# Two blocks of matmuls change places in a software-pipelined matmul loop

## The chip, the cores and the metric

The kernel runs on 1 core of a Trainium2 chip. A core has TensorE (PE, matmuls; PEld is its weight load), VectorE (DVE), ScalarE (ACT), GpSimd (POOL) and SyncE (SP, which here only issues transfers). The metric is the device time of one execution in microseconds, from start to end; lower is better.

## What is computed

One layer of a vision model on 64 images of 14 x 14 positions with 512 channels, 12,544 tokens in all:

```
xn  = layer_norm(x)
u,v = silu(xn @ Wu + bu), silu(xn @ Wv + bv)      # 1024 channels each
y   = toeplitz_conv_2d(v, rel_kernel(mlp))        # per channel, over 14 x 14 positions
x1  = x + (u * y) @ Wo + bo
t   = layer_norm(x1)                              # per token
ll  = haar low band of t over pairs of tokens and of channels, interpolated to 512 channels
h   = gelu(ll_up @ fc1 + b1)                      # 2048 hidden
out = x1 + inverse_haar(h @ fc2 + b2, other bands of t)
```

## The kernel before

The program runs in stages: the small network that makes the convolution's kernel, the values v, the convolution, and then the groups, which are the subject here. The groups' stage takes 128-token tiles, 98 of them, in 25 groups of four (the last has two). It is a software pipeline: step g works on the first half of the layer for the tiles of group g (`cur`) and on the second half for those of group g - 1 (`prev`), and stores those of g - 2 (`last`). Steps 0 to 2 and 23 to 26 are written out, and steps 3 to 22 run as a hardware loop on every engine but SP. Each engine runs its own program in its written order, and the engines meet by semaphores only.

To reach fp32 accuracy, each operand is split in a high and a low part, and each product is three matmuls (`three`, all recorded on line 1018). A step of PE has these blocks:

- `make_u(m)`, m = 0 to 7: x @ Wu for 128 channels of u, 12 matmuls into `work[m % 2]`. ACT then applies silu (L1139), and DVE multiplies by y and splits the product z into `zh` and `zl`, in two halves (L1252, L1255, L1257).
- `use_z(q)`, q = 0 to 7: z @ Wo into the four accumulators `acc`, 12 matmuls. It waits for `zl_ready`, which DVE counts up for each half of z(q).
- `make_ll()`: four transposes (L1043) of `s4`, the sums over pairs of tokens of the former tiles, into the bank `ffn[1]`. It waits for `s4_ready`. From `ffn[1]`, ACT rounds `llh` (L1129) and DVE then makes the rest `lll` (L1273) and `lln` (L1279).
- `make_h(m)` and `use_h(q)`, 16 each: the two matrices of the second half, from `llh` and `lll`. `make_h(0)` waits for `lll_ready`.

`s4` comes about so: at m = 3, 4 and 5 of a step, behind z(m), DVE normalizes two, one and one of the four former tiles (`second_norm`, L1197 to L1203), L1201 making `s` of each; POOL adds two tiles' `s` to an `s4` (`sum_four`, L987). The last `s` is thus made at m = 5, behind z(5).

DVE's order around the place is z(5), `second_norm(3)`, z(6), `lll`, `lln`, z(7); ACT's is u(6), `llh`, u(7). A z(m) with m >= 2 may be written once `use_z(m - 2)` is done (`wo_used`).

Of the kernel before, what the change touches and what calls it, by code (L numbers as in the profile page):

```python
# [826 lines left out]
def groups(nc, d, env):  # L827
# [7 lines left out]
    with ExitStack() as ctx:  # L835
# [72 lines left out]
        def halves(g, cur, m):  # L908

            return GT // 2 * DC * g + cur // 2 * m  # L910

        def iterations(eng, step):


            for g in range(3):
                step(g, tiles(g), tiles(g - 1), tiles(g - 2), tiles(g + 1), g)
            with eng.Fori(3, GROUPS - 2) as g:
                step(g, GT, GT, GT, GT, 3)
            for g in range(GROUPS - 2, GROUPS + 2):
                step(g, tiles(g), tiles(g - 1), tiles(g - 2), tiles(g + 1), 3)  # L920
# [92 lines left out]
        @block.tensor  # L1013
        def _(pe):
            def three(out, a, b, first, last):

                for i, (p, q) in enumerate(((0, 0), (0, 1), (1, 0))):
                    mm = nc.tensor.matmul(out, a[p], b[q], start=(first and i == 0), stop=(last and i == 2))  # L1018
                return mm

            def step(g, cur, prev, last, nxt, age):
                n, pairs = cur * P, prev * P // 2

                def make_u(m):
                    if m == 0:
                        pe.wait_ge(xtl_ready, GT * g + cur)
                    if m >= 2:
                        pe.wait_ge(u_ready, DC * g + m - 1)
                    elif age >= 2:
                        pe.wait_ge(h_act, 2 * HC * (g - 1))  # L1030
                    for k in range(EC):
                        c = slice(m * P, (m + 1) * P)
                        mm = three(work[m % 2][:, 0:n], [w[:, k, c] for w in env.wu], [t[:, k, 0:n] for t in (xth, xtl)],
                                   k == 0, k == EC - 1)
                    mm.then_inc(u_prod, 1)

                def make_ll():
                    pe.wait_ge(s4_ready, GT // 2 * (g - 1) + prev // 2)
                    if age >= 2:
                        pe.wait_ge(lln_ready, g - 1)  # L1040
                    for t in range(prev // 2):
                        for c in range(LC):
                            mm = nc.tensor.transpose(ffn[1][:, c * GP + t * P:c * GP + (t + 1) * P],  # L1043
                                                     s4[:, t, c * P:(c + 1) * P], ident[:])
                    mm.then_inc(ll_prod, 1)

                def use_z(q):
                    if age == 0 and q == 0:
                        pe.wait_ge(w_lo, WO)
                    for i in range(cur):  # L1050
                        if i % 2 == 0:
                            pe.wait_ge(zl_ready, halves(g, cur, q) + i // 2 + 1)
                        if age and q == 0:
                            pe.wait_ge(x1_ready, GT * (g - 1) + i + 1)
                        t = slice(i * P, (i + 1) * P)
                        mm = three(acc[i][:], [z[:, q % 2, t] for z in (zh, zl)], [w[:, q, :] for w in env.wo], q == 0, q == DC - 1)
                        if q == DC - 1:
                            mm.then_inc(acc_ready, 1)
                        elif i == cur - 1:
                            mm.then_inc(wo_used, 1)  # L1060

                def make_h(m):
                    if age == 1 and m == 0:
                        pe.wait_ge(w_lo, len(pieces))
                    if m == 0:
                        pe.wait_ge(lll_ready, g)
                    if m >= 2:
                        pe.wait_ge(h_act, 2 * (HC * (g - 1) + m - 1))
                    elif cur:
                        pe.wait_ge(u_ready, DC * g + DC - 1 + m)  # L1070
                    else:
                        pe.wait_ge(h_act, 2 * HC * (g - 1))
                    for k in range(LC):
                        c = slice(m * P, (m + 1) * P)
                        mm = three(work[m % 2][:, 0:pairs], [w[:, k, c] for w in env.w1], [t[:, k, 0:pairs] for t in (llh, lll)],
                                   k == 0, k == LC - 1)
                    mm.then_inc(h_prod, 1)

                def use_h(q):
                    pe.wait_ge(hl_ready, HC * (g - 1) + q + 1)  # L1080
                    for t in range(prev // 2):
                        c = slice(t * P, (t + 1) * P)
                        mm = three(ffn[t][:, 0:LL], [h[:, q % HR, c] for h in (hh, hl)], [w[:, q, :] for w in env.w2],
                                   q == 0, q == HC - 1)
                    mm.then_inc(h_used, 1)

                for m in range(DC):
                    if cur:
                        make_u(m)
                    if prev and m == DC - 2:  # L1090
                        make_ll()
                    if cur and m >= 1:
                        use_z(m - 1)
                if prev:
                    make_h(0)
                    make_h(1)
                if cur:
                    use_z(DC - 1)
                for m in range(2, HC):
                    if prev:  # L1100
                        make_h(m)
                        use_h(m - 2)
                if prev:
                    use_h(HC - 2)
                    use_h(HC - 1)

            iterations(pe, step)

        @block.scalar
# [286 lines left out]
```

## Time and profile before

| | |
|---|---|
| median of 3 runs | 2970.34 us (2968.09 to 2974.93) |
| profiled execution | 2974.31 us, span 2972.5 us |
| mean granted clock of TensorE | 0.977 of full |
| PE busy | 2809.6 us, 95% of the span |
| DVE / ACT / POOL busy | 1945.9 / 999.5 / 346.6 us |

The span goes from the first to the last instruction of the profiled execution; 1.81 us of its time lie outside the span. A busy share is an average over all stages. A matmul's recorded duration is longer than the distance to the next matmul, since they are pipelined; what a block costs is read from the starts.

### The profile page before, as it was taken

The numbers are of one execution on the slowest core, as the hardware profiler recorded it, in microseconds if no ns is written. First come the engines' busy times: TensorE is split into PE (matmuls) and PEld (weight loads), VectorE is DVE, ScalarE is ACT, GpSimd is POOL, SyncE is SP. The second block draws the span as 40 slices with busy tenths as digits, with TensorE's granted clock in tenths as the row PEclk, the third lists the DMA queues.
The fourth block names the chain that finished last, engine by engine and source line by source line (L and its number), as shares of the span: only waits on it lengthen the run. The fifth ranks groups of instructions, "written<-read, shape, count | busy, mean of one in ns | idle before, by whom it ended". The sixth has DMA issues, their size and how long they took to land.

```text
span 2972.5 us, 50388 instructions
## 1 busy us (share of the span) xinstructions
PE 2809.6 (95%) x17050; PEld 2411.1 (81%) x17050; DVE 1945.9 (65%) x3798; ACT 999.5 (34%) x1901; POOL 346.6 (12%) x303
## 2 busy tenths in 40 slices
PE   8999999999689989899999999999999999999998
PEld 6767877777588879678888888888888888888888
DVE  3466556565488888666666666666666666666674
ACT  5233333233223223333333333333333333333333
POOL 2021001011200000011111111111111111111110
PEclk9999999999899989999999999999999999999997
DMA  3356676766699997622222322222222222222320
GB/s 134 138 158 172 174 199 165 189 179 186 135 304 325 289 315 260 224 61 71 72 71 86 91 73 74 71 71 73 89 76 72 71 71 71 71 71 72 90 51 22
DMA packets 327544, 385.22 MB, mean 130 GB/s; under 512 B 89185, under 2 KB 239457, under 8 KB 321966
## 3 DMA queue, kind: packets, MB, share of 16 engines
q1 hardware_dynamic: 204154, 281.08, 31.4%
q10 hardware_dynamic: 123284, 102.79, 12.9%
q8 instruction: 60, 0.98, 0.1%
q14 instruction: 46, 0.38, 0.0%
HBM read 221.20 MB, written 162.53 MB: 129 GB/s over the span
## 4 chain that ended last, share of the span: by engine, by line
PE 42%; DVE 11%; issue 3%; POOL 1%; ACT 1%; SPq 0%; DMA 0%; DVEq 0%; ACTq 0%; POOLq 0%
PE work L1018 21%; PE acc L1018 11%; PE ffn L1018 9%; DVE zh L1255 3%; DVE u L1252 3%; DVE s L1201 2%; DVE r L1197 2%; POOL s L987 1%; DVE zl L1257 1%; ACT u L1139 1%; PE ffn L1043 1%; SPq L938 0%; DVE r L1203 0%; DMA x<-in_fc_wT 0%; DMA x<-w_scratch 0%
## 5 line engine op out<-in xcount | busy, mean ns | idle before, releaser
L1139 ACT ACTIVATE u<-work,bu 128x512 f32<-128x512 f32 (+1 forms) x200 | 136.1, 681 | 845.7 <-PE work L1018 745.3
L752 DVE STREAM_TRANSPOSE T<-xt 128x672 f32<-128x672 f32 x448 | 344.5, 840 | 65.9 <-PE psB L780 50.2
L1287 DVE TENSOR_TENSOR hl<-hf,hh 128x256 fp32r<-128x256 f32 (+1 forms) x400 | 168.3, 421 | 324.9 <-ACT hh L1159 324.9
L1018 PE MATMUL work<-xth,wu_hi 128*128 128x512 f32 (+1 forms) x800 | 315.1, 394 | 10.0 <-DVE xtl L1184 10.0
L1018 PE MATMUL acc<-wo_hi,zh 128*128 128x512 f32 x784 | 313.4, 400 | 11.1 <-DVE zl L1257 11.0
L598 PE MATMUL psVA<-wv_hi,xthA 128*128 128x512 f32 x784 | 322.0, 411 | 0.0
L1018 PE MATMUL work<-xtl,wu_hi 128*128 128x512 f32 (+1 forms) x800 | 314.5, 393 | 0.0
L1018 PE MATMUL work<-xth,wu_lo 128*128 128x512 f32 (+1 forms) x800 | 314.2, 393 | 0.0
L598 PE MATMUL psVA<-wv_lo,xthA 128*128 128x512 f32 x784 | 313.6, 400 | 0.0
L598 PE MATMUL psVA<-wv_hi,xtlA 128*128 128x512 f32 x784 | 313.4, 400 | 0.0
L1252 DVE TENSOR_TENSOR u<-u,y 128x256 f32<-128x256 f32 x392 | 191.1, 487 | 183.5 <-ACT u L1139 182.1
L1018 PE MATMUL acc<-wo_hi,zl 128*128 128x512 f32 x784 | 311.1, 397 | 0.0
L1018 PE MATMUL acc<-wo_lo,zh 128*128 128x512 f32 x784 | 310.2, 396 | 0.0
L1159 ACT ACTIVATE hf<-work,b 128x256 f32<-128x256 f32 (+1 forms) x400 | 188.6, 472 | 243.2 <-PE work L1018 236.0
L1018 PE MATMUL work<-llh,w_hi 128*128 128x256 f32 (+1 forms) x800 | 227.0, 284 | 2.2 <-DVE lll L1273 2.2
L555 DVE TENSOR_TENSOR vA<-psVA,bvb 128x512 f32<-128x512 f32 x196 | 126.1, 685 | 156.1 <-PE psVA L598 131.5
L1018 PE MATMUL work<-llh,w_lo 128*128 128x256 f32 (+1 forms) x800 | 228.0, 285 | 0.0
L1018 PE MATMUL work<-lll,w_hi 128*128 128x256 f32 (+1 forms) x800 | 228.0, 285 | 0.0
L1018 PE MATMUL ffn<-w_hi,hh 128*128 128x256 f32 x784 | 225.8, 288 | 0.3 <-DVE hl L1287 0.3
L1018 PE MATMUL ffn<-w_lo,hh 128*128 128x256 f32 x784 | 220.8, 282 | 0.0
L1018 PE MATMUL ffn<-w_hi,hl 128*128 128x256 f32 x784 | 220.7, 281 | 0.0
L809 ACT COPY yB<-psB 128x392 f32<-128x392 f32 x256 | 121.5, 488 | 294.1 <-PE psB L780 206.4
(133 smaller groups left out, 5617.1 us busy)
## 6 DMA issues: line engine op xcount, KB each, us to landing
y_scratch<-yB ACTq DMA_DIRECT2D x128, 392.0 KB, 8.8
xA<-in_x SPq DMA_DIRECT2D x98, 256.0 KB, 3.4
xt_scratch<-xtA SPq DMA_DIRECT2D x98, 256.0 KB, 3.4
xt<-xt_scratch SPq DMA_DIRECT2D x24, 1024.0 KB, 7.6
x<-in_x SPq DMA_DIRECT2D x24, 1024.0 KB, 5.2
out<-r SPq DMA_DIRECT2D x24, 1024.0 KB, 5.2
y<-y_scratch SPq DMA_DIRECT2D x232, 98.0 KB, 2.6
xt<-rel_kernel SPq DMA_DIRECT2D x256, 74.5 KB, 7.7
```

The costliest lines, as they stand in the source:

```text
L555: nc.vector.tensor_tensor(v[s][:, c], psV[s][n][:], bvb[:, c], ALU.add).then_inc(v_pre, 1)
L598: mm = nc.tensor.matmul(psV[s][n][:], a[:, k * P:(k + 1) * P], b[:, k, n * 512:(n + 1) * 512], start=(k == 0 and i == 0), stop=(k == EC - ...
L752: tr = nc.vector.transpose(turned[:, :, jj], windows)
L809: nc.scalar.copy(y[par][:, 2 * qq:2 * qq + 2, ::-1], ps[par * BANKS + qq][:, 0:2 * POS].rearrange("p (q n) -> p q n", q=2)).then_inc(y_out, 1)
L1018: mm = nc.tensor.matmul(out, a[p], b[q], start=(first and i == 0), stop=(last and i == 2))
L1139: nc.scalar.activation(u[:, m % 2, 0:n], work[m % 2][:, 0:n], ACT.Silu, bias=bu[:, m:m + 1]).then_inc(u_ready, 1)
L1159: nc.scalar.activation(dst, work[m % 2][:, 0:pairs], ACT.Gelu, bias=b1[:, m:m + 1]).then_inc(h_act, 1)
L1197: nc.vector.tensor_scalar(result[:, i, :], x1[:, i, :], mv[:, i, 0:1], rstd[:, i:i + 1], ALU.subtract, ALU.mult).then_inc(xn2_ready, 1)
L1201: nc.vector.tensor_tensor(s[:, i, :], even_odd[:, :, 0], even_odd[:, :, 1], ALU.add).then_inc(s_ready, 1)
L1252: nc.vector.tensor_tensor(z.rearrange("c (e p) -> c e p", e=2), z.rearrange("c (e p) -> c e p", e=2), y[:, m % YR, c].rearrange("c (p e) - ...
L1255: nc.vector.tensor_copy(zh[:, m % 2, c], z).then_inc(zh_ready, 1)
L1287: nc.vector.tensor_tensor(hl[:, m % HR, 0:pairs], hf[:, m % 2, 0:pairs], hh[:, m % HR, 0:pairs].bitcast(F32), ALU.subtract).then_inc(hl_re ...
```

## The change

In PE's loop over m, the call of `make_ll` at m = 6 moves from ahead of `use_z(5)` to behind it. Nothing else changes; the work is the same, instruction for instruction.

```diff
                 for m in range(DC):
                     if cur:
                         make_u(m)
+                    if cur and m >= 1:
+                        use_z(m - 1)
                     if prev and m == DC - 2:
                         make_ll()
-                    if cur and m >= 1:
-                        use_z(m - 1)
                 if prev:
                     make_h(0)
                     make_h(1)
```

On PE, in the loop's body (steps 3 to 22), after the last matmul of `make_u(6)` (into `work0`) there stood before:

```order
 L1018 MATMUL work0<-xth,wu_lo 128x512
 L1043 MATMUL ffn1<-ident,s4 128x128 [waits lln_ready,s4_ready]
 L1043 MATMUL ffn1<-ident,s4 128x128 x3
 L1018 MATMUL acc0<-wo_hi,zh 128x512 [waits zl_ready]
...
 L1018 MATMUL acc2<-wo_hi,zh 128x512 [waits zl_ready]
...
 L1018 MATMUL acc3<-wo_hi,zl 128x512
 L1018 MATMUL work1<-xth,wu_hi 128x512 [waits u_ready]
```

and there stands now:

```order
 L1018 MATMUL work0<-xth,wu_lo 128x512
 L1018 MATMUL acc0<-wo_hi,zh 128x512 [waits zl_ready]
...
 L1018 MATMUL acc2<-wo_hi,zh 128x512 [waits zl_ready]
...
 L1018 MATMUL acc3<-wo_hi,zl 128x512
 L1043 MATMUL ffn1<-ident,s4 128x128 [waits lln_ready,s4_ready]
 L1043 MATMUL ffn1<-ident,s4 128x128 x3
 L1018 MATMUL work1<-xth,wu_hi 128x512 [waits u_ready]
```

The four transposes with their wait moved behind the 12 matmuls into `acc`; the first matmul of `make_u(7)` follows in both. The same exchange stands in steps 1, 2, 23 and 24. Step 25 has no `cur`, and nothing moves in it.

On ACT nothing moved; this is its order at the place, in the loop's body, the first activation being u(6) and the last u(7):

```order
 L1139 ACTIVATE u<-work0,bu 128x512 [waits zl_ready]
 L1129 CAST llh<-ffn1 128x512 [waits ll_prod]
 L1135 REGISTER_ALU
 L1138 REGISTER_ALU [waits u_prod]
 L1139 ACTIVATE u<-work1,bu 128x512 [waits zl_ready]
```

ACT's `llh` waits for the transposes (`ll_prod`), and u(7) stands behind it. DVE, POOL and SP keep their orders too.

## Rows read from the trace of the kernel before

**Rows 1.** The page's head: the span.

```profile
span 2972.5 us, 50388 instructions
```

**Rows 2.** PE's waits, 1250 to 2972 us: us in total, times, longest.

```profile
PE ffn L1043 <- POOL s L987: 38.3, 23, 1.7
PE acc L1018 <- DVE zl L1257: 4.0, 2, 3.6
```

**Rows 3.** Chain that ended last, one loop step: start, us, what.

```profile
1866.26 1.24 POOL s L987
...
1867.55 0.66 PE ffn L1043 x4
```

**Rows 4.** PE's timeline, same step: start, duration, line, out<-in [idle before <-releaser].

```profile
1865.46 0.40 PE L1018 MATMUL work<-xth,wu_lo 128*128 128x512 f32 x1
1867.55 0.66 PE L1043 MATMUL ffn<-ident,s 128*128 128x128 f32 x4 [1.69 <-POOL s L987]
1867.96 0.48 PE L1018 MATMUL acc<-wo_hi,zh 128*128 128x512 f32 x1
1868.28 0.39 PE L1018 MATMUL acc<-wo_lo,zh 128*128 128x512 f32 x1
...
1870.84 0.39 PE L1018 MATMUL work<-xth,wu_hi 128*128 128x512 f32 x1
...
1873.63 0.39 PE L1018 MATMUL acc<-wo_hi,zh 128*128 128x512 f32 x1
```

**Rows 5.** DVE's timeline, same step: z(5), z(6), lll, lln, z(7).

```profile
1863.71 0.43 DVE L1257 TENSOR_TENSOR zl<-u,zh 128x256 fp32r<-128x256 f32 x1
...
1864.84 0.43 DVE L1257 TENSOR_TENSOR zl<-u,zh 128x256 fp32r<-128x256 f32 x1
...
1869.11 0.43 DVE L1257 TENSOR_TENSOR zl<-u,zh 128x256 fp32r<-128x256 f32 x1
...
1870.57 0.69 DVE L1273 TENSOR_TENSOR lll<-ffn,llh 128x512 fp32r<-128x512 f32 x1
1871.17 0.75 DVE L1279 SCALAR_TENSOR_TENSOR lln<-s,b 128x256 f32<-128x256 f32 x2
1874.72 0.42 DVE L1252 TENSOR_TENSOR u<-u,y 128x256 f32<-128x256 f32 x1 [2.80 <-ACT u L1139]
...
1875.51 0.43 DVE L1257 TENSOR_TENSOR zl<-u,zh 128x256 fp32r<-128x256 f32 x1
```

**Rows 6.** ACT's timeline, same step: llh and u(7).

```profile
1868.24 0.59 ACT L1129 CAST llh<-ffn 128x512 fp32r<-128x512 f32 x1 [1.58 <-PE ffn L1043]
1873.91 0.69 ACT L1139 ACTIVATE u<-work,bu 128x512 f32<-128x512 f32 x1 [5.08 <-PE work L1018]
```

**Rows 7.** PE's timeline in step 1, the same place.

```profile
1306.59 0.40 PE L1018 MATMUL work<-xth,wu_lo 128*128 128x512 f32 x1
1308.51 0.66 PE L1043 MATMUL ffn<-ident,s 128*128 128x128 f32 x4 [1.52 <-POOL s L987]
```

**Rows 8.** PE's timeline in step 24, which has two tiles of its own.

```profile
2898.86 0.80 PE L1018 MATMUL acc<-wo_hi,zh 128*128 128x512 f32 x1 [3.56 <-DVE zl L1257]
...
2904.15 0.89 PE L1043 MATMUL ffn<-ident,s 128*128 128x128 f32 x4
2904.80 0.48 PE L1018 MATMUL acc<-wo_hi,zh 128*128 128x512 f32 x1
```

**Rows 9.** DVE's timeline in step 24: the low part of z(5).

```profile
2901.15 0.42 DVE L1257 TENSOR_TENSOR zl<-u,zh 128x256 fp32r<-128x256 f32 x1
```

**Rows 10.** Stretches: us, then busy us (x) of PE, PEld, DVE, ACT, POOL; PEclk, DMA, GB/s.

```profile
1867.55:1937.48 69.93, 68.25 (x389) 58.99 (x389) 47.36 (x102) 24.45 (x49) 9.29 (x8) 1.00 0.26 75
2898.00:2905.00 7.00, 6.14 (x23) 5.56 (x24) 5.08 (x12) 0.47 (x1) 1.44 (x2) 0.52 0.00 0
2939.00:2968.00 29.00, 28.73 (x134) 28.31 (x133) 4.91 (x17) 9.53 (x31) 0.00 (x0) 0.50 0.06 24
```

**Rows 11.** The transposes of line 1043: duration ns min/median/max.

```profile
L1043 PE MATMUL ffn<-ident,s x98: 272/273/421, 1308.5 to 2935.1; 128*128 128x128 f32 x98
```

## The prediction

> **What bounds the kernel now.** I read the groups' stage alone, since only it changes; it takes the last 1,700 us or so of the 2972.5 us span [rows 1]. First the stretches: a loop step lasts 69.93 us, and in it PE is busy for 68.25 us, at the full granted clock, while DVE has 47.36 us of work and ACT 24.45 us [rows 10]. PE is the bound, and the question is where its last 1.7 us go. PE's list of waits answers: in this stage nearly all its idle time, 38.3 us in 23 waits, stands ahead of the transposes of line 1043 and is ended by POOL's addition; the next entry is 4.0 us in two waits [rows 2]. No wait of PE in this stretch is put down to a transfer. The chain confirms that the pause sets the end: it comes from POOL's `s4` straight into the transposes and then stays on PE [rows 3].
>
> The timeline gives the size. In the loop step shown, the last matmul of `make_u(6)` starts at 1865.46. A block of 12 matmuls takes 2.79 us (1870.84 to 1873.63), so 0.23 us each, and the next instruction could start at 1865.69. The transposes start at 1867.55 [rows 4]. The pause is 1.86 us; the view's 1.69 us is shorter, because a matmul's recorded end lies behind the start that the next one could have. Behind the transposes wait all of `use_z(5)` and what follows, and `use_z(5)` needs nothing of them: its `zl` halves end at 1864.14 and 1865.27 [rows 5], before the pause begins.
>
> **What the change does, part by part.**
>
> Removed: the pause. PE goes from `make_u(6)` into `use_z(5)` at 1865.69. Its first half is 1.55 us old by then; the second half is wanted six matmuls later, at 1867.09, and is 1.82 us old. So no wait takes its place there. `use_z(5)` ends at 1865.69 + 2.79 = 1868.48.
>
> Moved: the transposes, to 1868.48. Their data is ready at 1866.26 + 1.24 = 1867.50 [rows 3], 0.98 us ahead. From the first transpose to the next block's first matmul it is 0.41 us, and that matmul is followed after 0.32 instead of 0.23 us [rows 4]; both are paid before and after the change. An unstalled case is step 24, where PE reaches the transposes with their data there: 2904.15 to 2904.80, 0.65 us [rows 8], at about half the granted clock (0.52 in that stretch [rows 10]), which would be some 0.33 at full clock. I keep 0.41, the row at the same clock, and carry 24 x 0.08 = 1.9 us of possible gain into the range.
>
> What then comes later than before, relative to its users? `llh` starts 0.69 us after the first transpose (1867.55 to 1868.24 [rows 4, 6]), so at 1869.17, and ends at 1869.76. DVE takes `lll` at 1870.57 only because z(6) keeps it busy until then [rows 5]: 0.81 us to spare. ACT's u(7) stands behind `llh`, but waits for `make_u(7)`, which now ends 1.86 us earlier: u(7) at 1873.91 - 1.86 = 1872.05, long after `llh`. `lll` and `lln` keep their times on DVE, the latter ending at 1871.92, and z(7) wants to start at 1874.72 - 1.86 = 1872.86. The 2.80 us that DVE idles there [rows 5] shrink to 0.94 us and cover it all. `use_z(6)` comes at 1873.63 - 1.86 = 1871.77, and the first half of z(6) is ready at 1869.54: 2.23 us to spare. `make_h(0)` follows 2.79 us later and needs `lll`, done at 1871.26. So the whole of PE, ACT's u(7), DVE's z(7) and everything behind move up by 1.86 us in each step. No transfer is issued by the moved instructions, and SP's waits hang on counters of DVE and POOL, which move up with PE.
>
> The tightest covers are thus 0.81 us (`llh`), 0.94 us (DVE ahead of z(7)) and 0.98 us (`s4`). Were one gone, each microsecond beyond it would cost one per step.
>
> The sum. The 23 waits are steps 1 to 23. In the 20 steps of the loop the pause is 1.86 us. Steps 1, 2 and 23, written out, have 1308.51 - 1306.59 - 0.23 = 1.69 us [rows 7]. 20 x 1.86 + 3 x 1.69 = 42.3 us. Step 24 has no pause ahead of its transposes [rows 8]: its z(5) is ready at 2901.57 [rows 9], before PE could use it at 2904.15, so there two blocks merely change places, and I count nothing. The bound from above is that the later transposes make something wait for the whole of the six matmuls put ahead of them, 6 x 0.23 = 1.4 us, once. Against the profiled execution: 2974.31 - 42.3 = 2932.0 us. That execution lies 4.0 us above the median of the runs, 2970.34; against the median it is 2928.0 us, which I forecast, 1.4% less.
>
> A row that could speak against the moved transposes: each is recorded with 273 ns [rows 11], and four in a row would be 1.09 us, if they did not overlap, instead of the 0.41 us that the starts give.
>
> The Trainium skill states nearly the same of one transpose ("TensorE: Matmul & The Clock Gate", Part 4: PE-mode transpose: about 275 ns within a kernel), and lays it to memory latency. By that figure taken four times the transposes would, as an estimate, cost 1.10 us a step. The starts in this trace show them overlapping already, behind a pause and without one.
>
> **The rivals.**
>
> (a) The gain turns into a new wait. DVE is on the chain's side of the pause: from z(5) to `lln` it works with hardly a gap. If z(6), `lll` and `lln` end more than 0.94 us later than they do now, z(7) is late; its first `zl`, at 1875.51 + 0.43 - 1.86 = 1874.08 as forecast, is wanted by `use_z(7)` no sooner than the end of `use_z(6)`, 1871.77 + 2.79 = 1874.56, so after another 0.48 us and the time of `make_h(0)` and `make_h(1)`, which stand between, PE waits. Or `s4` ends 0.98 us later. Half of the 42.3 us gone would make 2949 us. For it: the covers are under 1 us. Against it: nothing in the change delays DVE or POOL, whose work up to z(6) hangs on u(6) and earlier matmuls, and those keep their places.
>
> (b) No change: another chain, DVE's, paces the step, and PE's pause reappears elsewhere: 2970 us. Against it: DVE has 22.6 us without work in a 69.93 us step, and 2.80 us of it right behind the place [rows 5, 10].
>
> (c) The transposes don't overlap behind a running block: 24 x (1.09 - 0.41) = 16.3 us given back, 2944 us. Against it speaks step 24, where they cost 0.65 us at half clock.
>
> (d) Slower: `use_z(5)` stands now ahead of `s4`'s users, and a late z(5) would stop PE in front of everything. It needs `zl` of z(5) 1.55 us later than now for a wait to appear, and 1.55 + 1.86 = 3.41 us later for a loss. Such lateness exists: in step 24, with half as many columns per block of `make_u`, PE waits 3.56 us for z(4) [rows 8]. With that wait at z(5) in every step of the 23, it would be 23 x 3.56 - 42.3 = 39.6 us slower, 2970.3 + 39.6 = 3010 us. Against it: in a full step the blocks are twice as long and z(5) is early.
>
> **How the numbers follow.** Chances: the forecast 0.86, (a) 0.06, (b) 0.03, (c) 0.02, (d) 0.03. A difference of 0.2% (6 us) is about what a measurement of this kernel can tell from none. Faster is the forecast with (a) and (c), 0.94; same 0.03; slower 0.03.
>
> The range. Lowest of the runs shown less 42.3 is 2925.8; less 1.9 for the transposes, and less what the clock may return at the end. The clock was at half, 1.2 instead of 2.4 GHz, in step 24, behind the wait of 3.56 us, and from 2939 us on, in the thin matmuls of the last two tiles [rows 8, 10]. The first stretch, 7.0 us at 0.52, would give back at most 3.4 us if the clock stayed up, the 29.0 us at 0.50 at most 14.5 us; the fall's place may shift with an end that comes 42 us earlier. I take the first in full and a little of the second: 2919. Upwards: the slowest run less 42.3 is 2932.6, with 1.4 for step 24 it is 2934.0, and a rest of 0.25 us in each of 23 steps, as the narrow covers allow, makes 2940. The likeliest case's own range is the same.
>
> **What would show it.** Right: line 1043 has no idle time by POOL's `s` in steps 1 to 23; a loop step lasts 69.93 - 1.86 = 68.07 us; `use_z(5)` starts 0.23 us after the last matmul of `make_u(6)`; DVE's idle time ahead of z(7) is about 0.94 us instead of 2.80; the distance from the first transpose to the next block is about 0.4 us. Wrong: idle time of PE ahead of `acc` (by `zl`), of `work` (by `lll`) or still at line 1043; a step above 68.5 us; or a step as long as forecast with an end that lies elsewhere by the clock.

## The result and the profile after

| | before | after |
|---|---|---|
| median | 2972.64 us (2968.09 to 2978.74, 4 runs) | 2929.97 us (2928.60 to 2939.11, 4 runs) |
| profiled execution | 2974.31 us, span 2972.5 | 2928.60 us, span 2926.8 |
| ratio | | 0.9862, 95% interval 0.9834 to 0.9889 |

The changed kernel is 1.4% faster, 42.7 us between the medians; 2928.0 us was forecast, in a range of 2919 to 2940. In a second set of runs it had 2928.96 us (2926.57 to 2931.11, 5 runs) against 2976.51, ratio 0.9844 (0.9825 to 0.9862).

PE's waits in the groups' stage, which answer to [rows 2] (us in total, times, longest):

```profile
PE acc L1018 <- DVE zl L1257: 4.0, 2, 3.6
PE work L1018 <- DVE xtl L1184: 3.2, 1, 3.2
PE work L1018 <- DVE lll L1273: 2.2, 1, 2.2
PE ffn L1043 <- DVE lln L1306: 0.9, 1, 0.9
```

The first row of [rows 2], 38.3 us ahead of the transposes by POOL's `s`, is gone, and no row has come or grown for it; the 4.0 us are those of before.

PE's timeline in a loop step, which answers to [rows 4] (start, duration, line, out<-in):

```profile
1848.97 0.40 PE L1018 MATMUL work<-xth,wu_lo 128*128 128x512 f32 x1
1849.21 0.39 PE L1018 MATMUL acc<-wo_hi,zh 128*128 128x512 f32 x1
...
1851.76 0.39 PE L1018 MATMUL acc<-wo_hi,zl 128*128 128x512 f32 x1
1851.99 0.60 PE L1043 MATMUL ffn<-ident,s 128*128 128x128 f32 x4
1852.34 0.48 PE L1018 MATMUL work<-xth,wu_hi 128*128 128x512 f32 x1
1852.66 0.39 PE L1018 MATMUL work<-xtl,wu_hi 128*128 128x512 f32 x1
```

`use_z(5)` starts 0.24 us after the last matmul of `make_u(6)`, where 2.09 us passed before the transposes. These now follow at the normal distance of 0.23 us, and the next block starts 0.35 us behind them, against 0.41 before.

DVE, ACT and POOL in the same step, which answer to [rows 3, 5, 6]:

```profile
1847.22 0.42 DVE L1257 TENSOR_TENSOR zl<-u,zh 128x256 fp32r<-128x256 f32 x1
...
1848.34 0.42 DVE L1257 TENSOR_TENSOR zl<-u,zh 128x256 fp32r<-128x256 f32 x1
...
1852.62 0.42 DVE L1257 TENSOR_TENSOR zl<-u,zh 128x256 fp32r<-128x256 f32 x1
...
1854.09 0.68 DVE L1273 TENSOR_TENSOR lll<-ffn,llh 128x512 fp32r<-128x512 f32 x1
1854.69 0.75 DVE L1279 SCALAR_TENSOR_TENSOR lln<-s,b 128x256 f32<-128x256 f32 x2
1856.30 0.43 DVE L1252 TENSOR_TENSOR u<-u,y 128x256 f32<-128x256 f32 x1 [0.86 <-ACT u L1139]
```

```profile
1852.62 0.59 ACT L1129 CAST llh<-ffn 128x512 fp32r<-128x512 f32 x1 [2.45 <-PE ffn L1043]
1855.49 0.69 ACT L1139 ACTIVATE u<-work,bu 128x512 f32<-128x512 f32 x1 [2.28 <-PE work L1018]
```

```profile
1849.77 1.25 POOL L987 TENSOR_TENSOR s<-s 128x256 f32<-128x256 f32 x1 [2.73 <-DVE s L1201]
```

`s4` ends at 1851.02, 0.97 us before PE comes for it, and DVE's idle time ahead of z(7) went from 2.80 to 0.86 us. DVE's chain is where it was with respect to `make_u(6)`; only PE's use of it moved.

The stretch of that step and that of the last two tiles' second half (us, then busy us (x) of PE, PEld, DVE, ACT, POOL; PEclk, DMA share, GB/s), which answer to [rows 10]:

```profile
1851.99:1919.96 67.97, 67.97 (x389) 59.05 (x388) 47.36 (x102) 24.43 (x49) 9.30 (x8) 1.00 0.27 77
2889.16:2926.80 37.64, 30.59 (x146) 30.06 (x146) 9.23 (x22) 10.47 (x34) 0.00 (x0) 0.55 0.11 42
```

PE is busy for the whole of the step. The average of 19 loop steps, by the starts of the transposes in steps 3 and 22, went from 69.91 us ((2776.36 - 1448.12) / 19) to 67.97 us ((2735.56 - 1444.10) / 19): 1.94 us less.

The 45.7 us between the two spans lie as follows, by the last matmul of `make_u(6)` in step 1 (1306.59 before, 1305.14 after) and in step 23 (2844.14 and 2800.50). Up to the first mark 1.45 us, where the programs are equal. Between the marks, 22 pauses, 1537.55 - 1495.36 = 42.19 us. Behind the second mark, with the 23rd pause, 128.36 - 126.30 = 2.06 us. So 44.25 us are the change's. The two profiled executions thus show the change more sharply than the medians, since whole times of one kernel differ by several us.

### The profile page after: what moved, and what is told of

Read it like the earlier page. It is cut to its first block, busy times and chain, and to the rows that moved or that the text cites. A ratio compares the mean times of both kernels' runs of the same rounds, so it can differ in the third digit from the quotient of the medians.

```text
span 2926.8 us, 50388 instructions
## 1 busy us (share of the span) xinstructions
PE 2805.5 (96%) x17050; PEld 2412.3 (82%) x17050; DVE 1945.9 (66%) x3798; ACT 999.1 (34%) x1901; POOL 346.6 (12%) x303
## 4 chain that ended last, share of the span: by engine, by line
PE 56%; DVE 1%; issue 1%; SPq 0%; DMA 0%; ACT 0%; POOL 0%; DVEq 0%; POOLq 0%
PE work L1018 28%; PE acc L1018 18%; PE ffn L1018 10%; PE ffn L1043 0%; SPq L938 0%; DMA x<-in_fc_wT 0%; DMA x<-w_scratch 0%; DVE zh L1255 0%; DVE u L1252 0%; ACT w_hi L1118 0%; DVE s L1201 0%; DVE zl L1257 0%; DVE xtl L1184 0%; DVE w_lo L1207 0%; DVE r L1230 0%
## 5 line engine op out<-in xcount | busy, mean ns | idle before, releaser
L1252 DVE TENSOR_TENSOR u<-u,y 128x256 f32<-128x256 f32 x392 | 191.3, 488 | 139.2 <-ACT u L1139 136.9
```

The costliest lines, as they stand in the source:

```text
L1252: nc.vector.tensor_tensor(z.rearrange("c (e p) -> c e p", e=2), z.rearrange("c (e p) -> c e p", e=2), y[:, m % YR, c].rearrange("c (p e) - ...
```

## The experiments

The theory was: PE lost time only because `s4` was there 1.8 us after PE asked for it, while the block behind was ready; the move covers the lateness, and the covers on DVE and ACT hold (a cover is the time by which a product is there before it is wanted). The rivals were that DVE's chain paces the step, that lateness of `llh` and `lll` is paid in full, and that the order on PE matters in itself. Each experiment ran on a chip with the kernel before, and ratios are against it. "Step" is the average of loop steps 3 to 22, by the starts of the transposes, as above (67.97 us in the changed kernel).

**s4 earlier, PE's order as before.** In the kernel before:

```diff
-            SECOND_NORM_AT = {3: (0, 1), 4: (2,), 5: (3,)}
+            SECOND_NORM_AT = {3: (0, 1), 4: (2, 3)}
```

> The kernel before, PE's order unchanged (transposes ahead of use_z(5)); DVE makes the last two of the former tiles' s both at m = 4, so that s4 is there before z(5). Theory (PE lost its time only because s4 came 1.8 us after PE was ready for it): s4 ends some 3 us sooner, about 1.5 us before PE wants it, the pause closes without any change on PE, and the time is that of the changed kernel, 2930 us, perhaps a few us more if z(5) now comes late for use_z(5), which needs it 0.35 us later than in the changed kernel. Rival (what counts is the order on PE, or DVE's chain paces the step): 2970 us as before, the pause staying or reappearing ahead of another block.

Measured: 2957.34 us, ratio 0.9937 (0.9920 to 0.9953), step 69.30 us. Neither number was met. PE's first wait, PE's timeline and DVE's in a loop step:

```profile
PE acc L1018 <- DVE zl L1257: 27.6, 25, 3.6
```

```profile
1856.22 0.60 PE L1043 MATMUL ffn<-ident,s 128*128 128x128 f32 x4
1857.87 0.50 PE L1018 MATMUL acc<-wo_hi,zh 128*128 128x512 f32 x1 [1.04 <-DVE zl L1257]
```

```profile
1851.41 0.43 DVE L1201 TENSOR_TENSOR s<-r 128x256 f32<-128x256 f32 x1
...
1853.06 1.40 DVE L1201 TENSOR_TENSOR s<-r 128x256 f32<-128x256 f32 x1
...
1855.10 0.96 DVE L1252 TENSOR_TENSOR u<-u,y 128x256 f32<-128x256 f32 x1
...
1857.39 0.42 DVE L1257 TENSOR_TENSOR zl<-u,zh 128x256 fp32r<-128x256 f32 x1
1857.73 0.42 DVE L1252 TENSOR_TENSOR u<-u,y 128x256 f32<-128x256 f32 x1
```

and POOL's additions beside it:

```profile
1852.65 1.53 POOL L1004 TENSOR_TENSOR x<-x,bo 128x512 f32<-128x512 f32 x1 [3.46 <-DVE r L1203]
1854.54 1.25 POOL L987 TENSOR_TENSOR s<-s 128x256 f32<-128x256 f32 x1 [0.36 <-DVE s L1201]
```

The pause for `s4` is closed without any change on PE, as the theory has it. But the first half of z(5), now behind two normalizations, is ready at 1857.81, while PE is through with the transposes at about 1856.57: PE goes on at 1857.87 and so waits 1.3 us there instead. The expectation had put z(5) too early, and the rows show by what. Counted from the last matmul of `make_u(6)`, the first half of z(5) is ready 3.14 us later than in the kernel before (1.82 us behind that matmul, at 1855.99; 1.32 us ahead of it before [rows 4, 5]). One normalization more is 1.65 us of this. The rest is that the second L1201 takes 1.40 instead of 0.43 us and the first L1252 of z(5) 0.96 instead of 0.42 us: both now run while POOL adds. So the theory was too narrow: what runs late is DVE's chain from z(3) on, and PE meets it at whichever product it asks for first.

**s4 later, PE's order as changed.** In the changed kernel:

```diff
-            SECOND_NORM_AT = {3: (0, 1), 4: (2,), 5: (3,)}
+            SECOND_NORM_AT = {3: (0, 1), 4: (2,), 6: (3,)}
```

> The changed kernel, with the last of the former tiles' s made behind z(6) instead of behind z(5). Theory: with z(6) started at u(6) (1850.2 on the changed kernel's clock) and done some 2.3 us later, the last s ends near 1853.5 and s4 near 1854.8, while PE reaches the transposes at 1852.0: a pause of about 2.8 us in each of 23 steps comes back, 2930 + 64 = 2994 us, slower than the kernel before. Rival (the move helped by PE's order as such, whatever s4 does): near 2930 us.

Measured: 3019.11 us, ratio 1.0133 (1.0111 to 1.0154), step 71.63 us. PE's first wait:

```profile
PE ffn L1043 <- POOL s L987: 65.7, 24, 2.8
```

The pause is about as long as was worked out: 2.8 us in the view, 2.92 us by the starts in the loop. The order on PE alone does not help. The time is 25 us above the 2994 of the expectation, of which the section on the hardware tells.

**The transposes behind make_u(7).** In the changed kernel (in step 25 they stay):

```diff
-                    if cur and m >= 1:
-                        use_z(m - 1)
-                    if prev and m == DC - 2:
+                    if prev and m == (DC - 1 if cur else DC - 2):
                         make_ll()
+                    if cur and m >= 1:
+                        use_z(m - 1)
```

> The transposes another 2.79 us later, behind make_u(7). Theory: the pause is closed already, so nothing more is gained: 2930 us. llh then ends near 1856.1, which holds u(7) back behind it on ACT by some 0.6 us and makes DVE's lll, lln and z(7) about 1.3 us later, inside the cover of 1.9 us that z(7) has ahead of use_z(7); lll ends near 1856.9, before make_h(0) at 1858.4: no new wait. Rival (each us by which llh and lll come later is paid): about 1.3 us in each of 24 steps, 2961 us.

Measured: 2928.86 us, ratio 0.9835 (0.9819 to 0.9851), step 67.98 us, no new wait of PE. As the theory has it: 2.8 us more of lateness cost nothing.

**The transposes behind use_z(6).**

```diff
-                    if prev and m == DC - 2:
+                    if prev and m == DC - 1:
                         make_ll()
```

> The transposes directly ahead of make_h(0), behind use_z(6), 5.6 us later than in the changed kernel. Theory: now the covers are gone. llh ends near 1859.0 and u(7) stands behind it on ACT, lll ends near 1859.8 while PE wants it at 1858.1: a wait of about 1.8 us ahead of make_h(0), and z(7) comes some 0.4 us late for use_z(7) on top: 1.8 to 2.2 us in 24 steps, 2973 to 2983 us, the whole gain lost to another wait. Rival (only a pause for s4 costs): 2930 us.

Measured: 2978.85 us, ratio 1.0011 (0.9993 to 1.0029), step 70.00 us. PE's first wait, and DVE and ACT in a loop step whose transposes start at 1878.30:

```profile
PE work L1018 <- DVE lll L1273: 36.0, 24, 2.2
```

```profile
1879.55 0.69 DVE L1273 TENSOR_TENSOR lll<-ffn,llh 128x512 fp32r<-128x512 f32 x1 [4.65 <-ACT llh L1129]
```

```profile
1878.93 0.59 ACT L1129 CAST llh<-ffn 128x512 fp32r<-128x512 f32 x1 [8.03 <-PE ffn L1043]
1879.41 0.69 ACT L1139 ACTIVATE u<-work,bu 128x512 f32<-128x512 f32 x1
```

As the theory has it: the step is 2.03 us longer than the changed kernel's, the whole gain is gone, and the wait stands ahead of `make_h(0)`, which starts 2.07 us behind the first transpose (1880.37), where an unstalled block follows after 0.35. The transposes thus have two good places out of four: early enough for `lll`, late enough for `s4`.

**More work on DVE ahead of z(7).** In the changed kernel, n = 2 and in a second run n = 6 statistics instructions behind `lln`; their results are not used (the number stands as n here):

```diff
+        probe, probed = sb("probe", [P, n, 6]), sem("probed")
...
                             ins.then_inc(rest_ready, 1)
+                            if cur:
+                                if age >= 2:
+                                    dve.wait_ge(probed, n * (g - 1))
+                                for i in range(n):
+                                    nc.vector.bn_stats(probe[:, i, :], bo[:]).then_inc(probed, 1)
```

> The changed kernel with two more statistics instructions of 0.64 us (128 x 512, on a constant, result unused) on DVE behind lln in each of steps 1 to 24: 1.28 us in the place where DVE idles 0.86 us ahead of z(7). Theory (covers as in the prediction): z(7) starts 0.42 us later, use_z(7) wants it 1.9 us after it is ready: no wait of PE, 2930 us. Rival (with the pause gone DVE's chain paces the step): 0.42 us in each of 24 steps, 2940 us.

Measured with 2: 2932.87 us (2917.40 to 2938.71), ratio 0.9869 (0.9840 to 0.9898), step 67.97 us, no longer than the changed kernel's. DVE, in a loop step:

```profile
1844.53 1.28 DVE L1287 BATCH_NORM_STATS2 probe<-bo 128x6 f32<-128x512 f32 x2
1845.72 0.41 DVE L1253 TENSOR_TENSOR u<-u,y 128x256 f32<-128x256 f32 x1
```

z(7) follows without idle time, so the first cover is used up, and PE does not wait: the second one holds.

> The same with six such instructions, 3.8 us. Theory: z(7) starts 2.9 us late, its cover ahead of use_z(7) is 1.9 us, so PE waits 1.0 us in 24 steps: 2955 us, with the wait standing ahead of acc by zl. Rival (DVE's chain paces the step): 2.9 us in 24 steps, 3000 us. Other rival (DVE has far more room than its rows show): 2930 us.

Measured with 6: 2959.02 us, ratio 0.9946 (0.9925 to 0.9967), step 68.85 us. PE's first wait:

```profile
PE acc L1019 <- DVE zl L1258: 19.7, 26, 3.6
```

PE pays 0.88 us a step for 3.65 us more on DVE; 1.0 had been worked out. So DVE has 3.65 - 0.88 = 2.77 us to spare behind `lln`, the two covers together, and its chain does not pace the step.

**Wide matmuls for the last two tiles.** The prediction left room in its range for the half clock at the end. In the changed kernel:

```diff
+                wide = GP if prev and not cur else pairs
...
-                        mm = three(work[m % 2][:, 0:pairs], [w[:, k, c] for w in env.w1], [t[:, k, 0:pairs] for t in (llh, lll)],
+                        mm = three(work[m % 2][:, 0:wide], [w[:, k, c] for w in env.w1], [t[:, k, 0:wide] for t in (llh, lll)],
```

> The changed kernel, where in step 25, which has only two tiles and no next step, the matmuls of make_h take all 256 columns of llh and lll instead of the 128 in use (the other columns hold the former step's values, and nobody reads their results). In the changed kernel these thin matmuls run for 30 us at a granted clock of 0.50. If the clock stays down because the work is thin, the wide ones bring it back to 1.00 and a block of make_h and use_h takes 9 x 0.117 = 1.05 instead of 1.92 us: up to 12 us less, 2918 us. Rival (the clock fell at the waits ahead of the stage and does not return): each make_h doubles at half clock, 14 x 1.28 = 18 us more, 2948 us. The move of the transposes has no part in it; it tests the prediction's term for the clock at the end.

Measured: 2915.56 us, ratio 0.9809 (0.9774 to 0.9843). The rival, a clock that stays down, is out by the granted clock: 0.88 from the transposes of step 25 to the end in this run, 0.55 in the changed kernel. Its price of 18 us was wrong too: twice the columns cost nearly nothing here. At half clock a `make_h` of 128 columns takes 1.17 us (2905.11 to 2906.28 in the changed kernel), one of 256 columns 1.28 us (2904.06 to 2905.34 in the last run below), which makes 14 x 0.11 = 1.5 us.

The edit was then run again, beside the changed kernel, and also in the kernel before.

> The changed kernel again, unedited, on the same chip as the next two. Theory (1.93 us less in 20 steps of the loop, 1.75 in steps 1, 2 and 23): 43 to 44 us under the kernel before, a ratio of 0.985.

Measured: 2928.96 us, as told above.

> The kernel before, transposes where they were, with the 256 columns in make_h of step 25 alone. Theory (two causes in two places): the gain of the wide matmuls, 14 us in the run with both, comes here too: 14 us under the kernel before, ratio 0.995, with the pauses ahead of the transposes unchanged. Rival (it came from the earlier end of the moved kernel, by where the clock falls): no gain, ratio 1.00.

Measured: 2968.48 us, ratio 0.9965 (0.9950 to 0.9981), 8 us by the medians; PE's wait for POOL's `s` is there as before, 38.8 us in 24 waits. The gain comes without the move, but is smaller than the 14 us expected. The stretch from the transposes of step 25 to the end:

```profile
2942.92:2969.70 26.78, 19.43 (x146) 18.79 (x146) 9.27 (x22) 10.51 (x34) 0.00 (x0) 0.87 0.15 60
```

It took 37.57 us in the kernel before (2934.93 to the end), 10.8 us more.

> Both edits: transposes behind use_z(5), and 256 columns in make_h of step 25. Theory: the two gains add, 44 + 14 = 58 us under the kernel before, ratio 0.9805, and clearly under the changed kernel's.

Measured: 2919.14 us (2913.58 to 2931.98), ratio 0.9815 (0.9790 to 0.9840). The same stretch:

```profile
2899.49:2926.30 26.81, 19.43 (x146) 18.78 (x146) 9.25 (x22) 10.47 (x34) 0.00 (x0) 0.89 0.15 60
```

26.81 us at 0.89 of the clock, against 37.64 at 0.55 in the changed kernel: 10.8 us less, as without the move. That is the edit's worth, and the two gains add; the 14 us had been read from medians of different sets. The whole times scatter more than this, because the stages ahead of the groups do: in the profiled executions of this version step 1's transposes started at 1304.51 and at 1318.52. The version is the fastest by its medians and by the trace; the intervals of its ratio and of the changed kernel's, 0.9790 to 0.9840 and 0.9825 to 0.9862, still overlap slightly.

## Why the prediction was right, and where a term was off

- **The pause**: 1.86 us in the loop and 1.69 us in the steps written out were forecast to go in 23 steps. They went: no idle time is left at line 1043 in those steps.
- **The transposes**: this term was mis-sized. I kept 0.41 us; an unstalled group takes 0.35 us, near the 0.33 that I had scaled from step 24 and put in the range only. 23 x 0.06 = 1.4 us more gain. The step fell by 1.94 us instead of 1.86, and the change's own part of the trace is 44.25 instead of 42.3 us. The transposes are most of that difference; where the remaining half a microsecond lies is open.
- **The nearness of the times**: that 2929.97 us lies within 2 us of the 2928.0 is partly luck. The forecast started from a median of three runs, 2970.34 us; with a fourth it was 2972.64, and in the second set 2976.51. The change itself took 1.95 us more off than forecast, and the two differences nearly cancel.
- **The covers**: 0.81, 0.94 and 0.98 us were forecast. Measured are 0.88 us for `llh` (1853.21 to 1854.09), 0.86 us ahead of z(7), most of the 0.08 us less being what the transposes gave back, and 0.97 us for `s4`. The experiments show where they end: six instructions use up the cover ahead of z(7) and the second one ahead of `use_z(7)`, together 2.77 us where 0.86 + 1.9 had been worked out, and the later `s4` brings its pause back. The cover of `llh` alone was overrun without loss by the transposes behind `make_u(7)`, since those of DVE took over.
- **Step 24** cost nothing: its wait of 3.6 us for z(4) is there as before, and no wait has joined it.
- **Rival (a)**, a new wait, did not come; the experiments behind `use_z(6)` and with six instructions show what it would have looked like. **Rival (b)**, DVE as the pace, is refuted by the step without a wait of PE, and by the 2.77 us that DVE has to spare. **Rival (c)** is refuted by the 0.35 us: four transposes overlap behind a running block, and the Trainium skill's 275 ns ("TensorE: Matmul & The Clock Gate", Part 4: PE-mode transpose) is the duration of one, as this trace also records it [rows 11], not the distance to the next. **Rival (d)**, a late z(5), did not come in the changed kernel; the experiment with an earlier `s4` made it, at 1.3 us a step.
- **The clock at the end** did not move: 37.64 us at 0.55, against 37.57 us from the same transposes before (2934.93 to the end). The range's lower end was thus not needed, while one run, 2939.11, came close to its upper end.

## What to carry to other kernels

When a bound engine pauses for a product that another engine makes late, look at the block behind the pause: if its inputs are already there, exchanging the two can gain the pause, as here, and the trace of before gives the size from the starts. Check then both ends of the moved piece, how early its input is and how late its output may be; here two places out of four were good, and the other two cost the same 2 us a step through different waits. Making the late product earlier by moving work on its own engine is not the same, since the work that it overtakes becomes late instead, here by more than the moved work's own length.

## What the runs showed of the hardware

In the kernel with the later `s4`, PE pauses 2.8 us in every step, and the steps alternate between 71.0 and 72.3 us. The 6.31 us behind the pause in two neighbouring steps (columns as above, the count of PE's instructions in brackets):

```profile
1815.69:1822.00 6.31, 6.30 (x23) 5.21 (x24) 1.85 (x5) 1.91 (x3) 1.18 (x1) 0.76 0.63 207
1888.02:1894.33 6.31, 6.31 (x30) 5.23 (x31) 3.15 (x9) 2.76 (x4) 1.19 (x1) 1.00 0.64 210
```

In every second step the granted clock stands at half (1.2 of 2.4 GHz) for part of the time behind the pause, 0.76 in the mean of this stretch, and PE gets through 23 matmuls and transposes instead of 30. In the kernel before, the 1.69 us pauses never did that in 23 steps. The Trainium skill says that the throttled clock is the default and that activity releases it ("TensorE: Matmul & The Clock Gate", Part 1). The fall behind the 2.8 us pauses agrees with that; the end of the kernel, told last here, does not follow from it, and there the rows decide.

The average step is 71.63 - 67.97 = 3.66 us longer than the changed kernel's, where 2.8 us were expected. The steps at full clock are 3.0 us longer: 2.92 us of pause by the starts and 0.06 us for transposes that start behind a pause. The other 0.66 us are the clock, 1.3 us in every second step. Over 23 steps that is 15 us for the clock and 5 us for the longer pause, of the 25 us by which the expectation missed; about half of the rest is step 24, which waits too (the 24th wait, 2.64 us). So a pause can cost more than its length.

DVE, too, depends on its neighbour. Here is the first half of z(6) in the changed kernel, with POOL's addition that runs beside its cast (L1255), and then the same half in the kernel with the later `s4`, where POOL is idle:

```profile
1850.33 0.96 DVE L1252 TENSOR_TENSOR u<-u,y 128x256 f32<-128x256 f32 x1
1851.33 1.26 DVE L1255 CAST zh<-u 128x256 fp32r<-128x256 f32 x1
1850.98 1.46 POOL L1004 TENSOR_TENSOR x<-x,bo 128x512 f32<-128x512 f32 x1
```

```profile
1883.40 0.43 DVE L1252 TENSOR_TENSOR u<-u,y 128x256 f32<-128x256 f32 x1 [1.52 <-ACT u L1139]
1883.86 0.29 DVE L1255 CAST zh<-u 128x256 fp32r<-128x256 f32 x1
```

The cast takes 1.26 instead of 0.29 us and ends 0.15 us behind POOL's addition. In the changed kernel's groups all 69 recorded casts that meet an addition of POOL take 1.23 us or more, and the 297 others 0.30 us or less. What the two engines share there, no run shows. In the kernel before, the cast of z(5), on DVE's chain to `s4`, is such a one (1.27 us from 1862.41), so this is part of the lateness of `s4`.

The other surprise is the end: matmuls of 128 columns run for 30 us at half clock although PE is recorded as busy nearly throughout [rows 10], and with 256 columns, half of them unused, the same stage keeps 0.89 of the clock and takes 10.8 us less. The distance between two matmuls hardly depends on that width in these rows, where each matmul has weights of its own: at half clock 0.21 us with 128 columns (2905.43 to 2905.64 in the changed kernel) and with 256 (2903.42 to 2903.63 in the kernel with both edits), at full clock 0.11 us (2892.07 to 2892.18) and 0.12 us (2902.70 to 2902.82).
